# Experts' remainders padded to 32 rows: 72 tiles in 18 groups in place of 80 tiles in 20 groups

**Trace summary.** The page is one execution under the profiler, slowest core; times in us unless marked ns, Lnnn a source line. Parts: engine busy times, 40 slices in busy tenths (PEclk is TensorE's granted clock), DMA queues, the critical chain, the costliest instruction groups (busy, mean ns, idle before and its releaser), DMA issues.

```text
span 445.6 us, 10515 instructions
## 1 busy us (share of the span) xinstructions
PE 377.2 (85%) x2982; PEld 286.3 (64%) x2982; DVE 332.9 (75%) x1029; ACT 277.5 (62%) x821; POOL 294.3 (66%) x383
## 2 busy tenths in 40 slices
PE   8989999999999999999999998769799988953000
PEld 3756787876787877787878786425587777842000
DVE  2865888986998986898999995773789999991010
ACT  1243577766677766777878785826599899960000
POOL 6334456775778776778788888763667777777700
PEclk9999999999999999999999999958999999996555
DMA  5999421151132121132121121127788776321297
GB/s 178 373 209 192 122 62 36 57 159 41 53 101 66 60 61 45 49 97 73 59 68 56 59 69 60 62 72 210 252 248 274 204 214 196 100 87 38 95 237 186
DMA packets 33721, 54.36 MB, mean 122 GB/s; under 512 B 7836, under 2 KB 26734, under 8 KB 33165
## 3 DMA queue, kind: packets, MB, share of 16 engines
q1 hardware_dynamic: 23360, 29.25, 24.3%
q0 software_dynamic: 7872, 21.40, 14.9%
q10 hardware_dynamic: 2432, 3.04, 2.2%
HBM read 31.56 MB, written 25.73 MB: 129 GB/s over the span
## 4 chain that ended last, share of the span: by engine, by line
PE 60%; DVE 14%; issue 7%; POOL 5%; DMA 5%; ACT 3%; DVEq 2%; SPq 0%; ACTq 0%; POOLq 0%
PE bank L1412 21%; PE bank L1369 9%; PE bank L1298 6%; PE bank L1550 4%; PE bank L1395 3%; PE X L1531 3%; PE bank L1402 3%; POOL out L649 2%; DVE vT L1226 2%; DVE rows L1240 2%; DMA xc_or_xin<-out 2%; PE X L1519 2%; DMA out<-vT,dest 2%; DVE vT L920 2%; PE X L1332 2%
## 5 line engine op out<-in xcount | busy, mean ns | idle before, releaser
L1412 PE MATMUL bank<-vT,prob 128*128 128x256 f32 x512 | 116.0, 380 | 1.8 <-POOL prob L575 1.8
L1412 PEld LDWEIGHTS bank<-vT,prob 128*128 128x128 f32 x512 | 94.9, 190 | 14.2 <-POOL prob L575 2.4
L649 POOL DMA_INDIRECT out<-vT,dest x80 | 78.7, 983 | 28.4 <-issue 18.0
L552 POOL DMA_INDIRECT slot_rows<-rows,slot x64 | 65.0, 1015 | 17.1 <-issue 15.4
L575 POOL TENSOR_TENSOR prob<-prob,ginv 128x1024 f32<-128x1024 f32 x32 | 61.2, 1914 | 21.1 <-DVE ginv L1024 21.1
L546 POOL TENSOR_TENSOR rstd<-rstd,half_neg 128x1 f32<-128x1 f32 x64 | 35.7, 558 | 44.5 <-ACT rstd L699 44.2
L760 ACT ACTIVATE prob<-prob 128x1024 f32<-128x1024 f32 x32 | 33.8, 1057 | 19.8 <-DVE prob L992 19.8
L988 DVE TENSOR_REDUCE gmax<-X 128x32 f32<-128x1024 f32 x32 | 39.2, 1224 | 7.9 <-PE X L1332 7.8
L1018 DVE TENSOR_REDUCE gsum<-prob 128x32 f32<-128x1024 f32 x32 | 38.7, 1208 | 3.6 <-ACT prob L760 3.5
L1226 DVE SCALAR_TENSOR_TENSOR vT<-bank,wgt,vT 128x256 f32<-128x256 f32 x80 | 33.2, 477 | 9.4 <-PE bank L1550 9.0
L992 DVE TENSOR_TENSOR prob<-X,gmax 128x1024 f32<-128x1024 f32 x32 | 39.2, 1224 | 1.1
(11 more groups left out here) (210 smaller groups left out, 843.7 us busy)
## 6 DMA issues: line engine op xcount, KB each, us to landing
xt<-x_tok SPq DMA_DIRECT2D x32, 128.0 KB, 2.1
values_s<-values SPq DMA_DIRECT2D x2, 2048.0 KB, 29.0
xc_or_xin<-slot_rows SPq DMA_DIRECT2D x26, 130.0 KB
out<-out POOLq DMA_DIRECT2D x4, 832.0 KB, 15.0
xc_or_xin<-x_cm SPq DMA_DIRECT2D x3, 1024.0 KB, 10.6
t<-slot_rows SPq DMA_DIRECT2D x16, 130.0 KB
keys_s<-keys SPq DMA_DIRECT2D x1, 2048.0 KB, 14.9
t<-slot_rows SPq DMA_DIRECT2D x24, 65.0 KB
```

The source lines that it names most:

```text
L552: g.indirect_dma_start(out=slots_d, out_offset=bass.IndirectOffsetOnAxis(ap=slot[:, t % RB, r:r + 1], axis=0), in_=rows[:, t % RB, r, :], ...
L649: g.indirect_dma_start(out=out, out_offset=bass.IndirectOffsetOnAxis(ap=dest[:, n % (2 * NB), k:k + 1], axis=0), in_=yb[:, n % NB, k, :], ...
L1412: mm = m.matmul(av_p, pr[:, j, :], vT[:, b % 2, j, :], start=(j == 0), stop=(j == KB - 1))
```

**Starting point.**

| what | before |
|---|---|
| median of 3 runs | 447.89 us |
| the profiled execution, time / span | 447.37 us / 445.6 us |
| PE busy | 377.2 us (85%) |
| DVE busy | 332.9 us (75%) |
| ACT busy | 277.5 us (62%) |
| POOL busy | 294.3 us (66%) |
| L649, indirect sends to `out` | x80, 78.7 us busy, 983 ns each |
| L1240, copies of values | x112, 35.0 us busy, 312 ns each |
| L871, copies of keys | x112, 24.6 us busy, 302 ns each |
| L1226, weighted outputs | x80, 33.2 us busy, 477 ns each |

**Task.**

```python
# xt: 4096 tokens x 256; keys: 32 experts x 256 x 64; values: 32 experts x 64 x 256
sel = sigmoid(xt @ expert_sel.T)
sel_val, sel_idx = top_k(sel, 2)
w = zeros((T, E)).at[arange(T)[:, None], sel_idx].add(sel_val)
h = relu(einsum('td,edh->teh', xt, keys))
out = einsum('teh,te,ehv->tv', h, w, values)
t = t + out
```

**Change tried.** Remainders are padded to 32 rows. An expert's rest of up to 127 rows, counted in quarters, is made up of a whole tile (4 quarters), or a half tile (2), a quarter tile (1), or a half and a quarter. The plan has four lists in place of three (whole tiles, rests of 4, of 2 and of 1 quarters). There are 72 tiles in 18 groups: 10 of whole tiles, 6 of half tiles, 2 of quarter tiles (four experts in one tile). A quarter group is loaded by 16 DMAs; its second pair of experts has keys and values in places of its own, and its hidden layer and its outputs are two matmuls, each for 64 rows, where a half tile has one of 128.

```diff
-SLOT_TILES = (2 * N // HALF + NE) // 2
+QUARTER = P // 4
+SLOT_TILES = -(-(2 * N + NE * (QUARTER - 1)) // P)
...
-        WHOLE_GROUPS = (2 * N - NE * HALF) // P // GROUP
+        WHOLE_GROUPS = (2 * N - NE * (P - QUARTER)) // P // GROUP
+        QUARTER_GROUPS = GROUPS - NE * QUARTER // P // GROUP
...
-            return 1 if n < WHOLE_GROUPS else 2
+            return 1 if n < WHOLE_GROUPS else 2 if n < QUARTER_GROUPS else 4
...
+        def quarter_keys(n, k, two):
+
+            return pads_as_keys[:, two, k] if n == QUARTER_GROUPS else kk_half[:, two, k]
+
+        def quarter_values(n, k, two):
+
+            return t2[:, QV + two * GROUP + k, :] if n == QUARTER_GROUPS else vv_half[:, two, k, :]
...
-                        for r in range(2):
-                            sp.dma_start(row_buffer(n)[r * HALF:(r + 1) * HALF, k, :],
-                                         slots_d[bass.ds(start[2 * k + r], HALF), :]).then_inc(ld_rows[n % XB], 16)
+                        size = P // parts(n)
+                        for r in range(parts(n)):
+                            sp.dma_start(row_buffer(n)[r * size:(r + 1) * size, k, :],
+                                         slots_d[bass.ds(start[parts(n) * k + r], size), :]).then_inc(ld_rows[n % XB], 16)
...
+            v.scalar_tensor_tensor(out=rest[:, :], in0=full_i[:, :], scalar=-4.0, in1=quarters_i[:, :],
+                                   op0=ALU.mult, op1=ALU.add).then_inc(plan, 1)
+            v.tensor_scalar(lists[:, 0, :], full_i[:, :], 4.0, None, ALU.mult).then_inc(plan, 1)
             dve.wait_ge(plan, 4)
+            v.tensor_scalar(lists[:, 1, :], rest[:, :], 4.0, 4.0, ALU.is_ge, ALU.mult).then_inc(plan, 1)
+            v.tensor_scalar(over_half[:, :], rest[:, :], 2.0, 2.0, ALU.is_ge, ALU.mult).then_inc(plan, 1)
...
+            dve.wait_ge(plan, 6)
+            v.scalar_tensor_tensor(out=twice_rest[:, :], in0=rest[:, :], scalar=2.0, in1=lists[:, 1, :],
+                                   op0=ALU.mult, op1=ALU.subtract).then_inc(plan, 1)
+            v.scalar_tensor_tensor(out=lists[:, 2, :], in0=lists[:, 1, :], scalar=-0.5, in1=over_half[:, :],
+                                   op0=ALU.mult, op1=ALU.add).then_inc(plan, 1)
             dve.wait_ge(plan, 9)
+            v.scalar_tensor_tensor(out=lists[:, 3, :], in0=over_half[:, :], scalar=-2.0, in1=twice_rest[:, :],
+                                   op0=ALU.mult, op1=ALU.add).then_inc(plan, 1)
...
+            v.tensor_scalar(ahead[:, 0:1], tincl[:, 3 * NE - 1:3 * NE], -1.0, -2.0 * P, ALU.mult, ALU.min).then_inc(plan, 1)
...
+            v.tensor_scalar(ahead[:, 1:2], ahead[:, 0:1], twice[:, 0:1], entry[:, 1:2], ALU.add, ALU.max).then_inc(plan, 1)
...
+            v.tensor_scalar(at_row[:, 1:2], ahead[:, 1:2], float(QUARTER), None, ALU.mult).then_inc(plan, 1)
...
+                if parts(n) == 4:
+                    for r in range(2):
+
+                        v.memset(hT_half[side_of(r), n % 2, :, QUARTER + r * QUARTER:2 * QUARTER + r * QUARTER], 0.0)
...
+                        into = (vv[side, n % 2, k // 2, 0, :] if parts(n) == 1 else vv_half[side, n % 2, k, :] if parts(n) == 2
+                                else quarter_values(n, k, r // 2)[side])
+                        done = v.tensor_copy(into, values_s[side, bass.ds(expert[entry_of(n, k, r)], 1), :].rearrange("p e n -> p (e n)"))
...
+                    for k in range(GROUP):
+                        for two in range(2):
+                            slots = slice(two * HALF, (two + 1) * HALF)
+                            for a in range(CH):
+                                mm = m.matmul(H_half[n % 2][:, k, slots], quarter_keys(n, k, two)[:, a, :], uT[:, n % 2, k, a, slots],
+                                              start=(a == 0), stop=(a == CH - 1))
...
+                if parts(n) == 4:
+                    for k in range(GROUP):
+                        for two in range(2):
+                            slots = slice(two * HALF, (two + 1) * HALF)
+                            mm = m.matmul(Y_p[n % 2][k % 2][slots, k // 2, :], hT_half[:, n % 2, k, slots],
+                                          quarter_values(n, k, two), start=True, stop=True)
```

More of the change, by code:

```diff
@@ L163, in attention_moe @@
         full_i = sb("full_i", [P, NE], I32)
-        lists = sb("lists", [P, 3, NE])
+        lists = sb("lists", [P, 4, NE])
         rest = sb("rest", [P, NE])
+        over_half = sb("over_half", [P, NE])
+        twice_rest = sb("twice_rest", [P, NE])
+        quarters_i = sb("quarters_i", [P, NE], I32)
         tiles_i = sb("tiles_i", [P, NE], I32)
-        tiles_f = sb("tiles_f", [P, NE])
         plan_f = t1b.rearrange("p b n -> p (b n)")
-        drow = plan_f[:, 0:3 * NE]
+        drow = plan_f[:, 0:4 * NE]
         plan_x = xt.rearrange("p b n -> p (b n)")
-        tincl, texcl = (plan_x[:, (24 + 3 * i) * NE:(27 + 3 * i) * NE] for i in range(2))
-        rowt = sb("rowt", [P, 3 * NE + 1])
-        next_e = sb("next_e", [P, 3, NE])
+        tincl, texcl = (plan_x[:, (24 + 4 * i) * NE:(28 + 4 * i) * NE] for i in range(2))
+        rowt = sb("rowt", [P, 4 * NE + 1])
+        next_e = sb("next_e", [P, 4, NE])
         padr = sb("padr", [P, NE])
@@ L195, in attention_moe @@
         at_row = sb("at_row", [P, 2])
-        junk = plan_x[:, 12 * NE:24 * NE].rearrange("p (n c e) -> p n c e", n=2, c=2)
+        ahead = sb("ahead", [P, 2])
+        junk = t1.rearrange("p b n -> p (b n)")[:, 0:16 * NE].rearrange("p (n c e) -> p n c e", n=2, c=2)
         sched_i = u1[0:4, 0, 0:P].bitcast(I32)
@@ L318, in sent_before, with all_sent @@
             return 16 * GROUP * (n // NB)
+        def all_sent(i):
+            return 16 * GROUP * len(range(i, GROUPS, NB))
         def side_of(k):
@@ L324, in entries, with entry_of, keys_at @@
         def entries(what, n):
+            if parts(n) == 4:
+                at = (n - QUARTER_GROUPS) * 4 * GROUP
+                return sched_i[2 * what + 1:2 * what + 2, at:at + 4 * GROUP]
             at = n * 2 * GROUP
-            part = 2 * what + at // P
-            return sched_i[part:part + 1, at % P:at % P + 2 * GROUP]
+            return sched_i[2 * what:2 * what + 1, at:at + 2 * GROUP]
+        def entry_of(n, k, r):
+            return k * max(parts(n), 2) + r
+        def keys_at(n, k, r):
+            if parts(n) == 1:
+                return kk_two[:, n % 2, k // 2, :, side_of(k)]
+            if parts(n) == 2:
+                return kk_half[:, n % 2, k, :, side_of(r)]
+            return quarter_keys(n, k, r // 2)[:, :, side_of(r)]
+        def quarter_keys(n, k, two):
+            return pads_as_keys[:, two, k] if n == QUARTER_GROUPS else kk_half[:, two, k]
+        def quarter_values(n, k, two):
+            return t2[:, QV + two * GROUP + k, :] if n == QUARTER_GROUPS else vv_half[:, two, k, :]
         def proj_work(s):
@@ L448, in _ @@
             sp.wait_ge(sched_out, 1)
-            starts = [sp.alloc_register(f"start{k}") for k in range(2 * GROUP)]
+            starts = [sp.alloc_register(f"start{k}") for k in range(4 * (GROUP - 1))]
             def load_group(n):
@@ L459, in load_group @@
                 else:
-                    start = loaded(sp, starts[:2 * (GROUP - 1)], entries(1, n)[:, 0:2 * (GROUP - 1)], NE * CAP)
+                    start = loaded(sp, starts[:parts(n) * (GROUP - 1)], entries(1, n)[:, 0:parts(n) * (GROUP - 1)], NE * CAP)
                 if n == NB:
@@ L845, in residual @@
                 done.then_inc(rebuilt, 1)
-            experts = [act.alloc_register(f"keys_expert{k}") for k in range(2 * GROUP)]
-            last_starts = [act.alloc_register(f"last_start{k}") for k in range(2)]
+            experts = [act.alloc_register(f"keys_expert{k}") for k in range(4 * GROUP)]
+            last_starts = [act.alloc_register(f"last_start{k}") for k in range(4)]
             def load_last_tile(n):
-                start = loaded(act, last_starts[:parts(n)], entries(1, n)[:, 2 * GROUP - 2:2 * GROUP - 2 + parts(n)], NE * CAP)
+                at = entry_of(n, GROUP - 1, 0)
+                start = loaded(act, last_starts[:parts(n)], entries(1, n)[:, at:at + parts(n)], NE * CAP)
                 if n == BY_ACT:
@@ L862, in keys_copied @@
             def keys_copied(n):
-                expert = loaded(act, experts, entries(0, n), NE - 1)
+                expert = loaded(act, experts[:entry_of(n, GROUP, 0)], entries(0, n), NE - 1)
                 if n >= 2:
@@ L869, in keys_copied @@
                     for r in range(parts(n)):
-                        into = kk_two[:, n % 2, k // 2] if parts(n) == 1 else kk_half[:, n % 2, k]
-                        done = a.activation(into[:, :, side_of(k if parts(n) == 1 else r)], keys_s[:, :, bass.ds(expert[2 * k + r], 1), :].rearrange(
+                        done = a.activation(keys_at(n, k, r), keys_s[:, :, bass.ds(expert[entry_of(n, k, r)], 1), :].rearrange(
                             "p a e n -> p a (e n)"), ACT.Copy)
@@ L1125, in _ @@
```

(64 more changed lines are left out.)

38 lines of the change are left out of this document (19 added, 19 removed).

**Predicted.** The prediction took GpSimd's stream of indirect sends, one every 1.286 us, to bound the expert stage. Sum: 447.9 - 10.3 (eight sends fewer) + 1.3 (plan) + 0.5 (late hand-overs) = 439.4 us, range 437.3 to 443.0 us.

**Outcome.** The edit saved 0.8% of the run time.

The new kernel takes 443.95 us (median of 11 runs, 441.04 to 449.81), the kernel before 447.5 us (median of 11). The ratio is 0.992, with a 95% interval of 0.990 to 0.994: a gain of 0.8%, where 8.5 us (1.9%) were forecast. Two of the eleven executions (449.67 and 449.81 us) lie over 1.5% above the fastest and stay out of the ratio. The executions of the new kernel scatter over 8.8 us, those of the kernel before over 1.8 us (446.59 to 448.37). The profiled execution took 446.14 us (span 444.3 us), 2.2 us above the new kernel's own median, so it shows somewhat more than the typical loss.

A forecast was written before the change was run, and what follows sets the result against it.

The forecast's parts named there:

- Eight sends fewer are 10.3 us, if the stream stays unbroken: Expert stage, GpSimd's indirect sends: two groups fewer save 8 x 1.286 = 10.3 us if sends never wait.
- The slack is used up, and I add half a microsecond: Expert stage: VectorE's lead of some ten microseconds over the sends is gone; late hand-overs add about 0.5 us.
- The forward count: VectorE's work counted from group 9 at about 352 us: last group weighted at 401 to 403 us, needed at 402.4.
- the way to the other side: Quarter groups: ScalarE, TensorE at lower clock and VectorE wait in turn, 10 us longer per group; about 451 us.
- The term for hand-overs: Expert stage: about half a microsecond added for hand-overs that come late.
- The copies: VectorE in a quarter group: 16 half-columns of values copied, not 8, so about 7.8 us in place of 5.2.
- The plan costs 1.3 us: VectorE's plan before the expert stage: seven more operations and lists of 128, not 96, columns cost about 1.3 us.

**Why the prediction was half right.**

**"Eight sends fewer are 10.3 us, if the stream stays unbroken": right, and the condition is what failed.** With its last two groups left out, the kernel before took 436.9 us, 11.2 us less, its sends without a break. The new kernel took 443.95 us with the same number of sends.

**The main cause.** Some 7 us are given back because GpSimd's sends, which wait for VectorE's weighted outputs, break ahead of each of the last three groups (15, 16 and 17; by 4.65, 3.60 and 1.95 us in the profiled execution). The first and the last break come from TensorE at half clock. After waits of 1.73 and 3.06 us for rows it was granted 0.50 of its clock from 386 to 394 us, and needed 6.75 us for a hidden layer that takes 3.7 to 3.9 us at full clock, with the outputs of the group before queued behind it; after a wait of 6.09 us for VectorE its last outputs took 3.68, not 1.95 us. With filler matmuls in the waits for rows and ahead of the last outputs, the rows as late as ever, the hidden layer took 3.68 us, both breaks were gone and the kernel took 441.4 us. With nine row DMAs fewer in the last group (three empty tiles loaded whole) the clock held in the hidden layer without fillers, the first break was gone, and the kernel took 440.1 us. So the lost clock is worth 2.6 us of the 7 by the fillers, and at most 3.8 us by the kernel with nine DMAs fewer.

The middle break is VectorE's work for the quarter groups, told below. It is 3.60 us in both of these runs too.

**What takes the clock** is shown less firmly. SyncE's load queue had no wait of its own. It needs on average 0.85 us for a DMA of 64 rows and 0.59 us for one of 32, so 5.1 us for a half group and 7.1 us for a quarter group, and ended at 382.1 us in both kernels, while the last group came up 7 us earlier in the new one. Hence TensorE's waits for rows, and the clock fell right behind them. But with two of four tiles loaded by ScalarE TensorE waited for no rows, but for ScalarE (1.15 us) and at other hand-overs, and the clock fell all the same, with breaks of 5.11, 3.60 and 1.63 us; and waits of 2.40 and 1.39 us, or of 2.99 and 1.84 us, left the hidden layer at 3.68 us. So a wait of TensorE's comes before each fall, but which waits cost the clock stays open.

**"The slack is used up, and I add half a microsecond": this is the step that failed.** The forward count let each engine work at its own pace, left SyncE's queue out of it, and kept TensorE's lower clock for the way to the other side. It put the last group's weighting at 401 to 403 us; it came at 410.2 us. VectorE's own work was forecast well enough: from group 9 (weighted at 353.39 us, where the forecast had 352) on it waited 0.31, 1.20, 6.45 and 3.61 us for TensorE's outputs, 11.6 us in all, and without these waits it would have been there at 398.6 us (410.2 less 11.6, an estimate). Counting SyncE's DMAs would have shown that rows come late: 96 in place of 90, in a queue that took 0.85 us for each half tile's piece already before (24 in 20.38 us). At this pace it could not end sooner, while the last rows were asked for sooner. The term for hand-overs was 0.5 us and measured 7.

**The copies.** The quarter group was put at 7.8 us of VectorE's time; it took 8.5 us (394.89 to 403.42 us) against 5.14 us of the stream. The size was about right, and the slack was thought just to cover it. With the clock held, this chain still breaks the stream once by 3.60 us, since the slack had gone. With half of the copies left out this break was 1.11 us. That kernel took 441.2 us, 2.8 us less by the medians, but in its profiled execution the clock had held in the hidden layer as well, and its four executions reach from 438.7 to 444.4 us, so the copies' own share can't be read from it. Half of the copies left out and fillers in the waits together gave 440.2 us, 1.1 us less than the fillers alone, because TensorE's order puts the outputs behind the late rows. About 3 us (440.1 against 436.9 us) stay with the quarter groups' chain: longer copies, late rows, and the last outputs at half clock after a wait of 6.4 us (3.68, not 1.95 us). How these 3 us divide was not settled.

**"The plan costs 1.3 us": too much.** It took 0.25 us more. Operations that don't need each other start 0.10 us apart though each lasts 0.18 us (294.63 and 294.73 us), and most of the new ones slipped in beside others.

**The way to the other side** (ScalarE, TensorE at a lower clock and VectorE waiting for each other in turn in the quarter groups, each group 10 us longer than the stream, 451 us) named the right mechanism and deserved to be in the sum. Its size was too large: a quarter group's chain took 3.4 us longer than the stream (8.5 against 5.14 us), and the three breaks together cost 9.3 us in the profiled execution.

The Trainium skill describes in "TensorE: Matmul & The Clock Gate", section "HAM oscillation — how this bites in real kernels", that matmuls behind a wait for a DMA start over at half clock. This trace agrees, with 0.50 in 386 to 394 us behind waits for rows; the two kernels whose hidden layer kept full clock behind such waits show that it does not happen behind each.

**What to carry to other kernels.**

When a stage gets shorter because its pacing engine has less to do, count every queue that feeds it, the DMA issuer too: DMAs per group times the time that the rows show for one, and when the last one is needed. Tiles made of more and smaller pieces save rows but multiply issues, copies and calls, and here these came in the last groups, where no later work hid them. Counting each engine's own work is not enough: here VectorE's was forecast about right, and its waits for TensorE made it late. And where executions of a new kernel scatter far more than before (8.8 against 1.8 us), one profile is one draw; compare medians. Where TensorE has short waits near the end, a wait may cost more in clock than in time, so read the granted clock of the stretch behind it.

**What the runs showed of the hardware.**

- A DMA from a computed address costs its issuer by the piece, not by its rows: in SyncE's queue of the new kernel on average 0.71 us for 128 rows (16 in 11.33 us), 0.85 us for 64 rows (24 in 20.46 us) and 0.59 us for 32 rows (24 in 14.21 us), short gaps between groups included. Whether the issue itself or the DMAs in flight set this pace no run here shows.
- The same DMAs in ScalarE's queue are not free either: six took 2.77 us and kept its next activation 2.29 us, and the kernel with two tiles of four loaded there took 449.65 us. The Trainium skill says in "DMA: Bandwidth & Descriptors", section "Issuing engines are not separate DMA queues", that several issuers save only sequencer time, "which is usually small relative to the DMA itself". No trace here sets one issue against its DMA; added up, the issues were not small for ScalarE, which had activations to run.
- TensorE's clock did not follow the longest wait in a simple way: waits of 1.73 and 3.06 us for rows were followed by 0.50, waits of 2.40 and 1.39 us in nearly the same places by 1.00, and waits of 2.99 and 1.84 us by 0.50 behind the first and 1.00 behind the second. What decides it no run here shows.
